# Reordering the last three slots of a routed feed-forward layer

### Which function is being tuned?

```python
x = x + xattn(layernorm(x), ctx)          # 64 batches, 32 rows, 256 columns
x = x + local_attention(layernorm(x))
h = layernorm(x)                          # 2048 rows of 256
e = argmax(h @ Wr + br)                   # one of 8 experts per row
h = gelu(h @ W1[e] + b1[e])               # 256 -> 1024
h = gelu(h @ W2[e] + b2[e])               # 1024 -> 512
x = x + (h @ W3[e] + b3[e])               # 512 -> 256
```

### Which lines change?

A third layer, that of slot 20, is put off until after the second layer of slot 21 and the first six of the transposes for slot 22. ScalarE does the first gelus of slot 21 before the second ones of slot 20, as GpSimd does with the `LO` parts. The results of slots 20 and 21 are no longer copied by ScalarE and added by GpSimd: VectorE adds the residual straight from PSUM. Their scatters are placed anew in GpSimd's program. In the last slot the first half of `h2` is rounded by VectorE, not ScalarE.

```diff
--- before.py
+++ after.py
@@ -301,6 +301,7 @@
         t2_filled = sem("t2_filled")
         gelu2_done = sem("gelu2_done")
         h2_hi_done = sem("h2_hi_done")
+        last_h2_rounded = sem("last_h2_rounded")
         h2_done = sem("h2_done")
         y_filled = sem("y_filled")
         y_copied = sem("y_copied")
@@ -457,6 +458,9 @@
         def last_but_one(i):
             return follows(i, 1) and not follows(i, 2)
 
+        def last_but_two(i):
+            return follows(i, 2) and not follows(i, 3)
+
         def before_by(n, i, run, q):
 
             if isinstance(i, int) and i < n:
@@ -834,7 +838,7 @@
             gather_slot(2)
             lo_h1(0)
 
-            for i in range(SLOTS):
+            for i in range(SLOTS - 2):
                 if i > 0:
                     add_residual(i - 1)
                 if i + 3 < SLOTS:
@@ -843,12 +847,14 @@
                     scatter_slot(i - 1)
                 if i + 2 < SLOTS:
                     lo_xT(i + 2)
-                if not last_but_one(i) and i != LAST:
+                if not last_but_two(i):
                     lo_h2(i)
-                if i + 1 < SLOTS:
-                    lo_h1(i + 1)
-                if last_but_one(i):
-                    lo_h2(i)
+                lo_h1(i + 1)
+            lo_h2(LAST - 2)
+            lo_h1(LAST)
+            scatter_slot(LAST - 2)
+            lo_h2(LAST - 1)
+            scatter_slot(LAST - 1)
             scatter_slot(LAST)
 
         @block.scalar
@@ -1026,8 +1032,8 @@
                         last = a.activation(h2[:, c, :], ps_t2[:, c * P:(c + 1) * P], ACT.Gelu,
                                             bias=bias_cols[:, bass.ds(e * (F2 // P) + E * F1 // P + c, 1)])
                     last.then_inc(gelu2_done, 1)
-                    act.wait_ge(gelu2_done, LAST + pair + 1)
-                    a.copy(h2_parts[HI][:, 2 * pair:2 * pair + 2, :], h2[:, 2 * pair:2 * pair + 2, :]).then_inc(h2_hi_done, 1)
+                act.wait_ge(gelu2_done, LAST + 2)
+                a.copy(h2_parts[HI][:, 2:4, :], h2[:, 2:4, :]).then_inc(h2_hi_done, 1)
 
             def second_layer(i, e):
                 act.wait_ge(t2_filled, i + 1)
@@ -1057,13 +1063,17 @@
                 copy_z2(i)
                 if is_last(i):
                     second_layer_last(expert_of(i))
-                    copy_y(i - 1, q - 1)
                     return
                 if follows(i, 2):
                     copy_xT(i + 2)
                 if last_but_one(i):
                     first_layer_last(expert_of(i + 1))
                     second_layer(i, expert_of(i))
+                    return
+                if last_but_two(i):
+                    first_layer(i + 1, expert_of(i + 1))
+                    second_layer(i, expert_of(i))
+                    copy_z1(i + 2)
                     return
                 second_layer(i, expert_of(i))
                 first_layer(i + 1, expert_of(i + 1))
@@ -1581,9 +1591,18 @@
                         k += 1
                         dve.wait_ge(rounded, k)
 
-            dve.wait_ge(y_filled, LAST)
-            for pair in range(2):
-                dve.wait_ge(h2_hi_done, LAST + pair + 1)
+            def output_rows(i):
+                q = i % AHEAD
+                dve.wait_ge(slot_in[q], 16 * (i // AHEAD + 1))
+                dve.wait_ge(y_filled, i + 1)
+                d.tensor_tensor(y[:, q, :], ps_y[:, 0:D], slot_x[:, q, 0:D], ALU.add).then_inc(y_done, 1)
+
+            output_rows(LAST - 2)
+            output_rows(LAST - 1)
+            dve.wait_ge(gelu2_done, LAST + 1)
+            d.tensor_copy(h2_parts[HI][:, 0:2, :], h2[:, 0:2, :]).then_inc(last_h2_rounded, 1)
+            for pair, hi_done in enumerate((last_h2_rounded, h2_hi_done)):
+                dve.wait_ge(hi_done, LAST + 1 if pair else 1)
                 d.tensor_tensor(h2_parts[LO][:, 2 * pair:2 * pair + 2, :], h2[:, 2 * pair:2 * pair + 2, :],
                                 f32(h2_parts[HI][:, 2 * pair:2 * pair + 2, :]), ALU.subtract).then_inc(h2_done, 1)
             dve.wait_ge(y_filled, SLOTS)
@@ -2041,7 +2060,10 @@
             def layer3_hi(i, e):
                 pe.wait_ge(w23_ready, 3 * e + 3)
                 pe.wait_ge(h2_hi_done, i + 1)
-                pe.wait_ge(y_copied, i)
+                if last_but_one(i):
+                    pe.wait_ge(y_done, i)
+                else:
+                    pe.wait_ge(y_copied, i)
                 t.matmul(ps_y[:, 0:D], ones_r[:, :], b3_parts[:, bass.ds(e * D, D)], start=True, stop=False)
                 layer3_products(e, PRODUCTS[0:2], range(F2 // P))
 
@@ -2057,8 +2079,8 @@
 
                 t.matmul(ps_last[:, 0:D], ones_r[:, :], b3_parts[:, bass.ds(e * D, D)], start=True, stop=False)
                 pe.wait_ge(w23_ready, 3 * e + 3)
-                for pair in range(2):
-                    pe.wait_ge(h2_hi_done, LAST + pair + 1)
+                for pair, hi_done in enumerate((last_h2_rounded, h2_hi_done)):
+                    pe.wait_ge(hi_done, LAST + 1 if pair else 1)
                     layer3_products(e, PRODUCTS[0:2], range(2 * pair, 2 * pair + 2), ps_last)
                 for pair in range(2):
                     pe.wait_ge(h2_done, LAST + pair + 1)
@@ -2101,12 +2123,14 @@
                 if follows(i, 1):
                     turn_z1_half(i + 1, 0)
                     turn_z1_pair(i + 1, 1, 0)
+                if last_but_one(i):
+                    layer3(i - 1, postponed.pop())
                 turn_z2(i)
                 if follows(i, 1):
                     turn_z1_pair(i + 1, 1, 1)
                 if follows(i, 2):
                     layer1(i + 2, ahead)
-                if last_but_one(i):
+                if last_but_two(i) or last_but_one(i):
                     postponed.append(expert)
                 else:
                     layer3(i, expert)
```

### Where does the old version spend its time?

The page is one execution under the profiler, slowest core; times in us unless marked ns, Lnnn a source line. Parts: engine busy times, 40 slices in busy tenths (PEclk is TensorE's granted clock), DMA queues, the critical chain, the costliest instruction groups (busy, mean ns, idle before and its releaser), DMA issues.

```text
span 707.2 us, 26666 instructions
## 1 busy us (share of the span) xinstructions
PE 687.9 (97%) x9301; PEld 581.3 (82%) x9302; DVE 475.2 (67%) x1462; ACT 451.4 (64%) x1073; POOL 442.9 (63%) x595
## 2 busy tenths in 40 slices
PE   8999999999999999999999969999999999999996
PEld 7888888888888888888888857888888888888885
DVE  4467777777777777777788889999943990278000
ACT  4656666666666676666666653666675757575753
POOL 6476665656566565656565635676767786777643
PEclk9999999999999999999999989999999999999998
DMA  7433233333323333343357324248034431262000
GB/s 214 119 87 85 70 78 96 93 82 82 96 72 93 94 88 74 76 96 91 87 154 246 129 83 165 97 123 300 23 106 159 170 113 60 82 223 65 25 7 1
DMA packets 56178, 74.35 MB, mean 105 GB/s; under 512 B 6589, under 2 KB 41950, under 8 KB 56128
## 3 DMA queue, kind: packets, MB, share of 16 engines
q1 hardware_dynamic: 49792, 60.63, 30.4%
q0 software_dynamic: 2992, 8.26, 3.8%
q10 hardware_dynamic: 3344, 4.80, 1.9%
HBM read 67.30 MB, written 7.27 MB: 105 GB/s over the span
## 4 chain that ended last, share of the span: by engine, by line
PE 92%; DVE 2%; issue 1%; ACT 1%; DMA 1%; POOL 1%; ACTq 0%; POOLq 0%; SPq 0%; DVEq 0%
PE ps_s L2023 18%; PE ps_kv L1603 12%; PE ps_kv L1611 11%; PE ps_p L1689 8%; PE ps_o L1675 6%; PE ps_s L1622 6%; PE ps_p L1971 4%; PE ps_kv L1971 4%; PE ps_o L2037 4%; PE ps_s L2002 2%; PE ps_m L1808 2%; PE ps_m L1754 2%; PE ps_m L1727 2%; PE ps_m L1812 2%; PE ps_s L2031 1%
## 5 line engine op out<-in xcount | busy, mean ns | idle before, releaser
L868 ACT ACTIVATE prob<-prob,neg_max 128x257 f32<-128x257 f32 x256 | 111.2, 501 | 42.9 <-DVE neg_max L1105 41.2
L1105 DVE CUSTOM_DVE_ANT_0 prob<-ps_s,mask_add 128x257 f32<-128x257 f32 x256 | 94.7, 421 | 64.0 <-PE ps_s L1622 63.7
L1573 DVE CAST w<-w_raw 128x512 fp32r<-128x512 f32 x94 | 71.0, 756 | 56.3 <-DMA w_raw<-in_L_ffn_W_dram 56.3
L1576 DVE TENSOR_TENSOR w<-w_raw,w 128x512 fp32r<-128x512 f32 x112 | 101.6, 910 | 3.7
L681 POOL TENSOR_TENSOR ctx_parts<-ctx_raw,ctx_parts 128x512 fp32r<-128x512 f32 x64 | 83.1, 1299 | 23.5 <-ACT ctx_parts L863 21.6
L2023 PE MATMUL ps_s<-w,h_hi 128*128 x368 | 91.1, 399 | 0.7 <-ACT h_hi L1017 0.6
L1611 PE MATMUL ps_kv<-wkv_hi,ctx_parts 128*128 128x256 f32 x512 | 84.6, 293 | 0.1
L1603 PE MATMUL ps_kv<-ctx_parts,wkv_hi 128*128 128x256 f32 x512 | 84.2, 292 | 0.2 <-POOL ctx_parts L681 0.2
L694 POOL COPY last_prob<-prob 128x4 f32<-128x4 f32 x64 | 12.1, 189 | 113.1 <-ACT prob L868 109.0
L876 ACT COPY v<-ps_kv 128x512 f32<-128x512 f32 x64 | 37.5, 587 | 70.2 <-PE ps_kv L1611 70.2
L806 POOL TENSOR_TENSOR h_lo<-h,h_hi 128x512 fp32r<-128x512 f32 x46 | 66.8, 1453 | 24.7 <-ACT h_hi L1004 19.8
(11 more groups left out here) (303 smaller groups left out, 1515.5 us busy)
## 6 DMA issues: line engine op xcount, KB each, us to landing
w_raw<-in_L_ffn_W_dram SPq DMA_DIRECT2D x24, 1024.0 KB, 7.1
ctx_raw<-in_ctx_turned_dram SPq DMA_DIRECT2D x63, 256.0 KB, 3.4
mask_add<-mask_dram SPq DMA_DIRECT2D x64, 128.5 KB, 3.3
w_raw<-in_L_ffn_W_dram SPq DMA_DIRECT2D x8, 512.0 KB, 3.6
rows_dram<-x3n ACTq DMA_DIRECT2D x15, 256.0 KB, 4.2
xt<-in_x_dram SPq DMA_DIRECT2D x16, 128.0 KB, 2.1
xr<-in_x_dram SPq DMA_DIRECT2D x16, 128.0 KB, 2.2
slot_x<-rows_dram,slot_ids POOLq DMA_INDIRECT x23, 3.9
```

The source lines that it names most:

```text
L868: a.activation(prob[:, g, :], prob[:, g, :], ACT.Exp, bias=neg_max[:, g:g + 1], scale=-1.0).then_inc(exp_done, 1)
L1105: d.tensor_tensor_reduce(prob[:, r, :], ps_s[r][:, 0:J], mask_add[:, k, :], -(HD ** -0.5), 3.0e38, ALU.add, ALU.min, neg_max[:, r:r + 1]). ...
L1573: d.tensor_copy(w[:, b, HI, part], raw[:, b, part]).then_inc(rounded, 1)
L1576: last = d.tensor_tensor(w[:, b, LO, part], raw[:, b, part], f32(w[:, b, HI, part]), ALU.subtract)
```

### How long did it take before?

| | |
|---|---|
| median of 3 runs | 708.28 us (708.06 to 709.68) |
| the profiled execution, its own time | 709.04 us |
| its span | 707.2 us |
| busy: PE, PEld, VectorE, ScalarE, GpSimd | 97%, 82%, 67%, 64%, 63% |
| share of the chain that ended last: PE | 92% |

### Did it help?

Change in run time: -0.23%.

| | before | after |
|---|---|---|
| median of 8 runs each | 708.17 us (707.43 to 709.68) | 706.32 us (705.6 to 709.25) |
| ratio to before | | 0.9977, 95% interval 0.9966 to 0.9987 |
| the profiled execution, its own time and span | 709.04, 707.2 us | 709.25, 707.5 us |

The change makes the kernel 0.23% faster, 1.6 us by the ratio (the interval is 0.9 to 2.4 us) and 1.85 us by the medians. The profiled execution of the changed kernel is its slowest one. Its time was lost before the part that changed: its first slot is transposed at 430.6 us, before it was 428.6, and slot 20's second layer starts at 672.66 instead of 670.16. So the two traces are not compared by the clock on the wall but by stretches, counted from the start of slot 20's second layer.

A forecast was written before the change was run, and what follows sets the result against it. The prediction took TensorE to bound the kernel almost everywhere where the change acts. Its terms, 1.1 + 0.2 + 0.6 = 1.9 us, gave 706.4 us, range 705.4 to 707.7.

The forecast's parts named there:

- TensorE idles 0.77 us ahead of slot 22's second layer and loses 0.64 us in it: Between slot 21's and 22's second layers and in the latter: moved layer fills idle time; 0.77 + 0.64 - 0.3 = 1.1 us.
- 0.3 us of this will stay: Slot 22's second layer: ScalarE's last two pairs depend on transposes still directly before the layer; 0.3 us of waiting left.
- ScalarE has its operands ready in time: Slot 22's second layer: with the third layer inside the gap, ScalarE has its first two pairs ready in time.
- only as a danger: Last second-layer gelus: ScalarE's changed order, with a held-up GpSimd and a delayed VectorE cast, eats the gain; 708.8 us.
- The split rounding gives 0.2 us: Last rounding: second pair's gelu need not wait for the first cast, 0.3 us; TensorE gets back about 0.2 us.
- The last scatter no longer waits for GpSimd: End: GpSimd is busy with slot 21's scatter until 701.77; last scatter could start at 701.47, not 702.08: 0.6 us.
- The rival: End: slot 20's scatter (about 1.0 us) delays last second-layer gelus, VectorE's sums its cast; 708.8 us, no separate chance given.
- The sum of the terms: Whole kernel: 1.1 + 0.2 + 0.6 = 1.9 us, so 706.4 us, 0.27% faster, just short of the 0.3% bound.

### Why was the prediction right?

The prediction was 706.4 us, the time is 706.32 us. The main cause is the third layer of slot 20: put between the second layers of slots 21 and 22, it fills idle time of TensorE. From the start of slot 20's second layer to the end of slot 22's, the trace has 24.30 us where it had 25.44. With that layer put back, and with it the old orders on ScalarE and GpSimd, the stretch was 25.47 us again and the time 707.51 us. That is 1.24 us over the control, a kernel that is the changed one but for one free register operation per slot (706.27 us, 24.29 us). The rest of the gain lies behind slot 22's second layer: the last scatter starts 5.43 us after it (5.62 in the control) instead of 6.48. Point by point:

- *TensorE idles 0.77 us ahead of slot 22's second layer and loses 0.64 us in it; 0.3 us of this will stay, so the move gains 1.1 us.* Right in both sizes. The trace shows 1.14 us of gain and slot 22's second layer at 5.90 us, 0.28 us over its free length of 5.62. That the rest hangs on the two transposes left behind the third layer was shown by moving them too: 5.61 us for the layer and 0.3 us less for the stretch.
- *ScalarE has its operands ready in time.* Right, but the prediction looked only at the first two pairs of slot 22. It named the changed order on ScalarE only as a danger, and did not see that the move needs it: slot 21's first gelus must go ahead of slot 20's second ones. With the old order on ScalarE and GpSimd, TensorE waited 1.23 us for ScalarE's cast at slot 21's second layer, and the stretch took 25.77 us, so nothing was left of the move's gain; the time was 707.98 us. The two engines' orders were not tried apart.
- *The split rounding gives 0.2 us.* Too small, as far as can be told: with it put back alone the last sum started 5.21 us after slot 22's second layer, 0.30 us later than in the control and 0.48 us later than in the changed kernel. VectorE's cast of half the tile takes 0.28 us against ScalarE's 0.41 us, which the prediction did not count.
- *The last scatter no longer waits for GpSimd, which is busy with the scatter of slot 21: 0.6 us.* The mechanism is right: with the sum of slot 21 back on GpSimd, the last scatter started 0.72 us after its own sum had ended instead of 0.28. The size is 0.39 us against the control and 0.58 us against the changed kernel; with the whole rounding on ScalarE it is 0.54 us. The split rounding also shortens this path, since it brings ScalarE's copy of slot 21 0.45 us forward (from 3.66 to 3.21 us after slot 22's second layer), and so the two gains are not independent. The prediction added 0.2 and 0.6 us to 0.8; the two together measured 0.83 us by the control and 1.02 us by the changed kernel.
- *The rival: GpSimd's scatter of slot 20 holds up the last gelus, and VectorE's sums delay its cast.* Wrong here in both halves. With the scatter put behind the subtraction for slot 21, the subtraction came no sooner, as it waits for ScalarE's cast: GpSimd then idled for 1.12 us, and the scatter of about 1 us had stood in that time. The first gelu of the last slot started at 1.72 instead of 1.74 us. The sum ahead of VectorE's cast costs nothing in the changed kernel: the cast starts 2.39 us after slot 22's second layer, and with that sum on GpSimd, so nothing ahead of it, it started at 2.45. The sum begins to cost when the gelus come earlier. With the copy of `z2` halved they came 0.28 us earlier, yet the cast still started at 2.39 us, and only with the cast ahead of the sum at 2.14.
- *The sum of the terms, 1.9 us, just short of 0.3%.* It agrees with 1.85 us by the medians, with 1.6 us by the ratio, and with the stretches up to the last scatter: 31.92 us before, 29.91 us in the control and 29.73 us in the changed kernel. That the time came out within 0.1 us of the prediction is luck: the measured gain is known only to lie between 0.9 and 2.4 us, and the terms at the end only to 0.2 us.

### What carries over to other kernels?

Look for work that depends on nothing near it and put it where the critical engine waits for another one: the time it occupied before is gained as far as the wait reaches, here 1.14 of 1.54 us. Such a move also makes the next stage of the critical engine start earlier, so the engine that feeds that stage needs a new order at the same time; with the old order the stretch was no shorter than before the move, 25.77 us against 25.44. Before you fear that an instruction holds up the one behind it, look what the one behind waits for: if that comes later, the instruction stands in idle time. Near an end where two chains run side by side, don't take it for granted that gains add: ask for each what the other chain would then set, try all four combinations, and know how far the same stretch differs from kernel to kernel before you read a small difference.

### What did the runs show of the hardware?

- The stretch from slot 22's second layer to the last sum differs by up to 0.2 us between kernels that do the same there: 4.73 and 4.74 us in two kernels, 4.82 to 4.92 us in the others with the split rounding and the whole copy of `z2`. In the control the eight weight loads of `h_hi` in the last third layer took 1.22 us, in the changed kernel 1.06 us, with VectorE and ScalarE at the same distances to within 0.04 us. What sets this was not found; the register operation doesn't, since one of the two short ones has it. It is as large as some of the terms above, so a difference of 0.1 us there means nothing.

```profile
696.60 1.22 PEld L2056 LDWEIGHTS ps_p<-w,h_hi 128*128 128x128 f32 x8 [0.23 <-issue]
699.92 1.06 PEld L2056 LDWEIGHTS ps_p<-w,h_hi 128*128 128x128 f32 x8 [0.23 <-issue]
```

(The first line is of the control, the second of the changed kernel.)

- From the start of the last scatter to the end of the span it is 5.1 to 5.2 us in the kernel before, the changed one and the control (5.12, 5.11, 5.17 us), whether another scatter ran directly ahead of it or not. The Trainium skill, page "DMA: Bandwidth & Descriptors", section "Anatomy of one DMA — SWDGE (gpsimd) path", gives a DMA a fixed cost of about 2 us, most of it the receipt of the write. The scatters of the kernel before and of the changed one took 2.1 us at the least from issue to landing, which agrees in size; no trace splits the 5.1 us.
